# Side jobs of an attention stage: 32-column tiles beside the degrees, transposes behind the products

## The edit

Side jobs fall into two kinds. The degrees' transposition, X's products and the projections q and k stay behind the degrees of their step, and are now written as four times as many multiplications, each of a 32-column tile; the degrees' transposition takes only every 32nd column of the identity, and its reader takes 16 columns of M instead of 512. The other side jobs (the transposes of Y and of the normalized x, and the folding of weights) move from behind the degrees of their step to behind the products of the next step, ahead of its scores. VectorE's two reads of Y's transposes move from ahead of the multiplication of steps 3 and 5 to behind it.

```diff
--- before.py
+++ after.py
@@ -1101,6 +1101,11 @@
     return None
 
 
+def in_quarters(what):
+
+    return what[:-1] in ("deg", "x", "q", "k")
+
+
 def side_counts():
 
     order = []
@@ -1170,6 +1175,7 @@
         row = lambda b: b.rearrange("(a n) -> a n", a=1).to_broadcast([P, D])
         cols = lambda half: slice(half * HALF, (half + 1) * HALF)
         tiles = lambda half: slice(half * 4, half * 4 + 4)
+        quad = lambda j: slice(j * HD, (j + 1) * HD)
 
         def wait_multiplied(eng, g):
             eng.wait_ge(ah_dve, g + 1)
@@ -1339,7 +1345,9 @@
                 if what[:-1] == "deg":
                     pe.wait_ge(ds_ready, NH * i + half + 1)
                     for c in range(4):
-                        mm = pe.transpose(M[:, c * P:(c + 1) * P], DS[:, c * P:(c + 1) * P], ident[:, :])
+                        for j in range(HEADS):
+                            mm = pe.matmul(M[quad(j), c * HEADS:(c + 1) * HEADS], DS[:, c * P + j * HD:c * P + (j + 1) * HD],
+                                           ident[:, ::HD], start=True, stop=True)
                 elif what[:-1] == "y":
                     pe.wait_ge(yT_ready, NH * i + half + 1)
                     for c in range(4):
@@ -1357,10 +1365,12 @@
                         mm = pe.transpose(M[:, c * P:(c + 1) * P], X[:, 4 * half + c, :], ident[:, :])
                 elif what[:-1] == "x":
                     for c in range(4):
-                        mm = pe.matmul(M[:, c * P:(c + 1) * P], xnT[:, (4 * half + c) * P:(4 * half + c + 1) * P], W[:, 2, :],
-                                       start=True, stop=True)
+                        for j in range(HEADS):
+                            at = (4 * half + c) * P + j * HD
+                            mm = pe.matmul(M[quad(j), c * P:(c + 1) * P], xnT[:, at:at + HD], W[:, 2, :], start=True, stop=True)
                 else:
-                    mm = pe.matmul(M[:, :], W[:, "qk".index(what[0]), :], xnT[:, cols(half)], start=True, stop=True)
+                    for j in range(HEADS):
+                        mm = pe.matmul(M[quad(j), :], W[:, "qk".index(what[0]), quad(j)], xnT[:, cols(half)], start=True, stop=True)
                 mm.then_inc(side_full, 1)
 
             for i in range(B + 2):
@@ -1368,12 +1378,16 @@
                     g = STEPS * i + n
                     if g >= UNITS and is_graph((g - UNITS) // STEPS):
                         products(*divmod(g - UNITS, STEPS))
+                    behind = side_job(*divmod(g - 1, STEPS)) if g > 0 else None
+                    if behind and not in_quarters(behind[0]):
+                        side(*behind)
                     if is_graph(i):
                         scores(i, n)
                     if g >= 2 and is_graph((g - 2) // STEPS):
                         degrees(*divmod(g - 2, STEPS))
-                    if side_job(i, n):
-                        side(*side_job(i, n))
+                    job = side_job(i, n)
+                    if job and in_quarters(job[0]):
+                        side(*job)
 
         @block.scalar
         def _(act):
@@ -1486,7 +1500,7 @@
 
             def read_degrees(i, half):
                 dve.wait_ge(side_full, full[f"deg{half}", i])
-                found = M[:, :].rearrange("p (c h k) -> p c h k", c=4, h=HEADS)[:, :, :, 0]
+                found = M[:, 0:4 * HEADS].rearrange("p (c h) -> p c h", c=4)
                 wait(dve, raw_ready, 2 * i + half - 1)
                 dve.tensor_scalar(deg[:, tiles(half), :], found, 1.1754944e-38, None, ALU.max).then_inc(deg_ready, 1)
                 dve.tensor_scalar(mask[:, tiles(half), :], found, 0.0, None, ALU.is_gt).then_inc(side_free, 1)
@@ -1550,10 +1564,6 @@
                 for n in range(STEPS):
                     if n == 2 and is_graph(i - 1):
                         read_degrees(i - 1, 1)
-                    if n == 3 and is_graph(i - 2) and i - 2 < B - 1:
-                        scale_Y(i - 2, 0)
-                    if n == 5 and is_graph(i - 2) and i - 2 < B - 1:
-                        scale_Y(i - 2, 1)
                     if n in (6, 7) and is_graph(i):
                         make_X(i, n - 6)
                     if n == 10 and is_graph(i):
@@ -1562,6 +1572,8 @@
                         leak_qk(K, i, "k1")
                     if is_graph(i):
                         multiply(STEPS * i + n)
+                    if n in (3, 5) and is_graph(i - 2) and i - 2 < B - 1:
+                        scale_Y(i - 2, n // 4)
                     if n == 4 and is_graph(i - 1):
                         scale_X(i - 1, 1)
                     if n == stats_step(i) and i < B:
```

## What the kernel has to compute

```python
X = _heads(lrelu(node_feats @ W_lin + b_lin), B, N)
q = _heads(lrelu(node_feats @ W_q), B, N)
k = _heads(lrelu(node_feats @ W_k), B, N)
att = jax.nn.sigmoid(jnp.einsum('bhxd,bhyd->bhxy', q, k) * scale)
adj_h = adj_matrix[:, None] * att
deg = jnp.sum(adj_h, axis=-1)
dis = jnp.where(deg > 0, deg ** (-0.5), 0.0)
A = dis[..., :, None] * adj_h * dis[..., None, :]
Y = jnp.einsum('bhxy,bhyd->bhxd', A, X)
```

## Baseline

| what | before |
| --- | --- |
| time, median of 3 runs | 1495.6 us (1494.74 to 1497.23) |
| span of the profiled execution | 1493.8 us |
| PE busy in the span | 1391.9 us (93%) |
| DVE busy in the span | 995.1 us (67%) |
| ACT busy in the span | 751.4 us (50%) |
| L1437, VectorE's multiplication by the adjacency | 128 times, mean 2288 ns |
| L1407, ScalarE's sigmoid | 128 times, mean 1880 ns |
| L1331, weight loads of the degrees (32 columns) | 1024 times, busy 20.2 us in all |
| L1360, multiplications of X's products | 128 times, busy 19.1 us in all |
| L1363, multiplications of the projections | 60 times recorded, busy 34.7 us in all |

### Its profile

One profiled execution on the slowest core, in us unless ns is written; L12 is line 12 of the kernel. 1 busy time (PEld: TensorE's weight loads), 2 busy tenths in 40 slices (PEclk: granted clock), 3 DMA queues, 4 the chain that ended last, 5 costly groups with the idle time before them and its releaser, 6 DMA issues. The chain is left out here.

```text
span 1493.8 us, 24991 instructions
## 1 busy us (share of the span) xinstructions
PE 1391.9 (93%) x8978; PEld 808.4 (54%) x8978; DVE 995.1 (67%) x2209; ACT 751.4 (50%) x1189; POOL 650.5 (44%) x487
## 2 busy tenths in 40 slices
PE   4999999899999999987899999999999789999998
PEld 1455455569999999752222222222222467773488
DVE  2467776643333333249879999999998699966632
ACT  2365655634444444335655655555554467874110
POOL 1117776750000000367587585583113488971000
PEclk9999999999999999999999999999999999999999
DMA  9757737365778776544233434344322321004034
GB/s 302 269 171 275 270 124 227 96 194 173 231 233 228 232 231 217 148 129 147 86 123 113 142 107 126 114 119 137 93 92 65 103 65 44 15 1 93 1 93 136
DMA packets 207599, 215.26 MB, mean 144 GB/s; under 512 B 23269, under 2 KB 164709, under 8 KB 207476
## 3 DMA queue, kind: packets, MB, share of 16 engines
q1 hardware_dynamic: 199284, 196.81, 43.1%
q0 software_dynamic: 8192, 16.86, 3.6%
HBM read 168.54 MB, written 45.07 MB: 143 GB/s over the span
## 5 line engine op out<-in xcount | busy, mean ns | idle before, releaser
L1407 ACT ACTIVATE c_AH<-c_S 128x2048 f32<-128x2048 f32 x128 | 240.6, 1880 | 202.2 <-PE c_S L1304 202.2
L1437 DVE TENSOR_TENSOR c_AH<-c_AH,c_A 128x2048 f32<-128x2048 f32 x128 | 291.9, 2288 | 30.3 <-ACT c_AH L1407 29.9
L1248 POOL DMA_INDIRECT G<-ys,slots x102 | 186.3, 1827 | 92.2 <-DVE x L1447 63.5
L817 ACT ACTIVATE a_A<-a_DG,a_A 128x256 f32<-128x256 f32 (+1 forms) x192 | 93.7, 527 | 208.4 <-PE a_DG L684 207.2
L537 POOL DMA_INDIRECT rows<-a_S,a_slots x128 | 134.0, 1047 | 48.9 <-issue 38.1
L564 POOL DMA_INDIRECT a_A<-ys,slots x16 | 16.4, 1024 | 294.0 <-DMA ys<-a_A 289.4
L1304 PE MATMUL c_S<-c_Q,c_K 32*128 32x512 f32 x928 | 132.3, 639 | 11.0 <-DVE c_K L1533 4.2
L1331 PE MATMUL c_DG<-c_AH,c_ones 128*32 128x512 f32 x1024 | 136.4, 605 | 6.2 <-DVE c_AH L1437 6.2
L1317 PE MATMUL c_YA<-c_AH,c_XT 128*32 128x512 f32 x1024 | 133.1, 600 | 4.1 <-DVE c_XT L1501 4.1
L655 PE MATMUL a_AG<-a_A,x 128*128 128x512 f32 x256 | 114.1, 599 | 5.1 <-DVE a_Z L898 5.1
L684 PE MATMUL a_DG<-a_A 128*128 128x256 f32 (+1 forms) x336 | 99.8, 420 | 7.2 <-ACT a_A L817 6.0
(11 more groups left out here) (392 smaller groups left out, 2520.3 us busy)
## 6 DMA issues: line engine op xcount, KB each, us to landing
a_A<-in_dram SPq DMA_DIRECT2D x72, 578.0 KB, 3.9
a_A<-in_dram SPq DMA_DIRECT2D x32, 1024.0 KB, 9.7
c_A<-in_dram SPq DMA_DIRECT2D x128, 256.0 KB, 2.8
a_A<-rows SPq DMA_DIRECT2D x71, 129.0 KB, 3.2
ys<-a_A SPq DMA_DIRECT2D x71, 128.0 KB, 2.3
a_X<-in_dram SPq DMA_DIRECT2D x8, 512.0 KB, 12.7
a_R<-in_dram SPq DMA_DIRECT2D x8, 512.0 KB, 4.7
stream<-a_R SPq DMA_DIRECT2D x8, 512.0 KB
```

What stands on the lines that cost most here:

```text
L817: act.activation(hT[g % 2][:, f, 0:size(g)], up_bank(g, f)[:, 0:size(g)], ACT.Gelu, bias=w_of(g)[:, F_N + f:F_N + f + 1]).then_inc(h_ready, 1)
L1248: pool.indirect_dma_start(Gt[k][:, t, :], None, ys, bass.IndirectOffsetOnAxis(ap=slots[:, k, T * i + t:T * i + t + 1], axis=0), bounds_che ...
L1407: act.activation(AH[g % UNITS][:, :, :], S[:, :, :], ACT.Sigmoid, scale=HD ** -0.5).then_inc(att_ready, 1)
L1437: dve.tensor_tensor(ah[:, :, :], ah[:, :, :], A[g % ADJ_BUFS][:, :].unsqueeze(1).to_broadcast([P, HEADS, HALF]), ALU.mult).then_inc(ah_dve, 1)
```

## Timing with the edit

Change in run time: -0.33%.

| | before | changed |
| --- | --- | --- |
| time, median of 20 runs each | 1495.33 us (1492.29 to 1498.34) | 1490.13 us (1487.62 to 1494.74) |
| ratio, 95% interval | 1 | 0.9967 (0.9958 to 0.9976) |
| span of the profiled execution | 1493.8 us | 1487.8 us |

The changed kernel is 0.33% faster. From here the trace is read by *step distance*: the time between the starts of two sigmoids of ScalarE, 16 to a graph. In the fourth, fifth and sixth graphs the distances repeat to 0.03 us, so one of these graphs stands for them, and the sum of its 16 distances is the *period*. The seventh is 0.8 us shorter in both kernels; there VectorE has no gathered rows to add in step 12 (1.22 us of work in the others).

A forecast was written before the change was run, and what follows sets the result against it. The prediction took VectorE and TensorE to bound the attention stage together. Per graph, 0.3 to 0.8 us gained against about 0.6 lost came close to nothing, hence 1494 us, 8 in 10 between 1484 and 1504.

The forecast's parts named there:

- Projections and X's products: TensorE, four projections a graph and two sets of X products: 0.29 us less each in 32-column tiles, up to 1.7 us.
- The degrees' pair: Degrees' transpositions on TensorE: if limited by their number of small multiplications, some 0.4 us more each, 0.8 us a graph.
- The transposes behind the products: Transposes on TensorE, four a graph: each saves one switch of tiling, about 0.1 us.
- X's first products: VectorE's read of Y's transposes ends at about 992.0 instead of 989.7, holding X's products 1.85 us longer in six graphs.
- That lateness: Much of TensorE's lateness is absorbed before the next graph's scores, which wait for VectorE; VectorE loses perhaps 0.6 us a graph.
- VectorE, busy 57.74 of 60.30 us: Attention stage: VectorE and TensorE bound it together, leaving at most 2.56 us a graph, some 18 us over seven graphs.
- The sum: Per graph: about 0.3 to 0.8 us gained where VectorE waits, about 0.6 lost, so close to nothing; TensorE nets about 1.3 us.

## Review

### Why the prediction was right in direction and range, and where its steps missed

The forecast was 1494 us, between 1484 and 1504, with a chance of 0.42 for faster; the kernel takes 1490.1 us instead of 1495.3 us, 0.33% less. The main cause: the side jobs of TensorE now have the same 32-column tile shape as the degrees and products on either side of them. With these tiles alone, everything else as before, the kernel is 0.71% faster (a graph takes 58.4 instead of 60.6 us). The new order takes part of that back; the order alone is 0.65% slower (a graph takes 62.0 us). A step below is the time between the starts of two sigmoids, 16 to a graph.

- **Projections and X's products save 0.29 us each by having no change of shape beside them: right, slightly low.** The steps with a projection went from 4.12 to 3.78 us, X's second products from 4.15 to 3.80 us. With projections in 64-column tiles, still smaller than the array, these steps took 4.07 us, so it is the same shape that counts. The Trainium skill, TensorEngine Tiling, Key Properties, says: "Changing tiling mode (not just tile) drains the TensorE". The traces agree: with 64-column tiles between the 32-column ones a step is 0.29 us longer than with 32-column tiles throughout.
- **The degrees' pair costs 0.4 us more because of its many small multiplications: wrong in sign.** This term of the sum failed. The price was built on the number of instructions, and that does not limit here: 32 multiplications of 4 columns in four tiles start within 0.25 us, 8 ns apart, and the step is 0.42 us shorter. The same 4 columns through the full array, in 8 multiplications, took 0.98 us and made the step 0.40 us longer than the plain transposes. By the Trainium skill, TensorEngine Tiling, Instruction Overhead, a multiplication costs about 60 cycles however few its columns; an estimate from it, at the granted 2.4 GHz, is 0.8 us for 32 in a row and 0.2 us with four tiles side by side, and the trace bears out only the second. For the 8 through the full array the same estimate would be 0.2 us, and there the measured 0.98 us decides.
- **The transposes behind the products save 0.1 us each: right for three, wrong for one.** Three of the four steps are 0.14 us shorter. The fourth, with Y's second transposes, is 0.59 us longer: ahead of the products they used to run while TensorE waited for VectorE's scaling of X anyway; behind them they delay the scores. The prediction did not look at what the old place was hiding.
- **X's first products start 1.85 us later, since VectorE reads Y's transposes behind a multiplication: right in mechanism, the size too high.** TensorE waits 1.15 us there, and the step is 5.15 us instead of the 3.80 us it has without the wait, 1.35 us more. The forecast left out that TensorE is late already: Y's second transposes, behind the products, put the degrees ahead of X's products 0.59 us later, and the two delays overlap. With the order alone the two steps together grew by 1.80 us, close to the 1.85 us. The prediction also read the old start of X's products as set by the read; it was not: the read had ended 0.45 us before, and they followed the degrees by 1.00 us.
- **That lateness is mostly absorbed before the next graph, where the scores wait for VectorE anyway: wrong.** With only VectorE's reads of Y's transposes put back ahead of the multiplications, a graph takes 58.3 instead of 59.6 us and the kernel is 0.70% faster than before instead of 0.33%: 1.29 of 1.35 us reach the graph's time. The next graph's scores do wait for VectorE's K, but from VectorE's multiplication of step 12 to the next graph's first sigmoid it is 12.4 us in every kernel measured. In the kernel before and in the changed one this run starts when the sigmoid of step 12 is done, so what is late before it stays late, and TensorE's saving within it is lost: the projection of step 13 saves 0.34 us and the wait for K grows by 0.32 us. What bounds this run is VectorE's own work: in the seventh graph, where it has 1.22 us less to do there, the graph is 0.8 us shorter.
- **VectorE, busy 57.74 of 60.30 us, leaves at most 2.56 us a graph: right as a floor, but no bound on the changed kernel.** (A graph takes 60.63 us and VectorE is busy 58.08 us of it, which leaves 2.55 us.) With 2.0 us of VectorE's work a graph left out ahead of that run, the graph still took 59.59 us: the share was an average. The kernel with the reads put back comes close to the floor, with VectorE busy 57.8 of 58.3 us.
- **The sum came near by luck, since the misses offset each other.** The tiles and three of the moved transposes saved 3.31 us on TensorE where 1.3 was forecast, the two lost places cost 1.94 us where 0.6 was booked. Adding up the changed kernel: four projections -1.34, degrees -0.85, X's second products -0.35, three transposes -0.42, against +0.59 at Y's second transposes, +1.00 at X's first products (1.35 lost, 0.35 saved by the tiles) and +0.32 in the wait for K, gives -1.05 us a graph (measured 60.63 to 59.59, -1.04). Over the last five graphs this makes 5.1 us. The first three take 176.9 instead of 177.9 us: the second is 1.87 us shorter, but the third is 0.87 us longer, as VectorE waits 3.22 us instead of 2.42 us in it for gathered rows. The profiled executions differ by 6.0 us, the medians by 5.2 us.

### What to carry to other kernels

On TensorE, price a small job by the tile shape of its neighbours as well as by its columns: between 32-column groups a full-array or 64-column projection cost about 0.3 us more than the same work in four tiles, and 32 tiny tiled multiplications can be cheaper than four transposes. Before a job is moved, look at what wait it fills where it stands, and who needs its buffer next. Two engines above 95% busy do not show which of them bounds: take some work from one, or move one reader, and see whether the period moves. Look also for a run of instructions without a gap that leads into the next period: work that is saved counts if it shortens this run or lets it start earlier.

### What the runs showed of the hardware that was not expected

- The step with 32 multiplications of 4 columns in four column tiles (0.25 us from the first of them to the next products) is cheaper than with four full-array transposes of 128 columns (0.59 us to the next products).
- Weight loads of the next group start about 0.42 us ahead of its multiplications when both groups have 32-column tiles, and only together with them when either side has 64 columns or the full array.
- Taking 2.0 us of work a graph out of an engine that was busy 97.6% of the time (VectorE, ahead of a wait) changed the graph's 59.59 us by nothing, to 0.01 us.
